# Layers 6, 9 and 12 of a 12-layer decoder rebuilt, with the shared expert's third group of tokens moved in front of the experts

## The chip, the cores and the metric

The kernel runs on one core of a Trainium2 chip. The metric is device microseconds from launch to end. Before the change the median of three runs was 3086.62 us (3083.37 to 3091.7).

## The reference

The model carries 2048 tokens of width D = 256 in fp32 through twelve layers, each `x = _layernorm(x + layer(x))`, of three kinds in turn: self-attention or a state space model, cross-attention, feed-forward. The change rebuilds three of the four feed-forward layers:

```python
# layer 6 (index 5)
def ternary_quantize(w):
    threshold = 0.7 * jnp.mean(jnp.abs(w), axis=-1, keepdims=True)
    q = jnp.where(w > threshold, 1.0, jnp.where(w < -threshold, -1.0, 0.0)).astype(w.dtype)
    return w + jax.lax.stop_gradient(q - w)
q_weight = ternary_quantize(weight)
return jnp.einsum('bsi,oi->bso', x, q_weight) + bias
...
# layer 9 (index 8), 1024 hidden
gate_up = jnp.einsum('bsh,oh->bso', h_shard, w_gate_up)
gate, up = jnp.split(gate_up, 2, axis=-1)
h = jax.nn.silu(gate) * up
out = jnp.einsum('bsi,hi->bsh', h, w_down)
...
# layer 12 (index 11), E = 8 experts of H = 352, C = 2048 / 8 = 256 slots each
probs = jax.nn.softmax(xt @ Wg, axis=-1)
eidx = jnp.argmax(probs, axis=-1)
gate = jnp.take_along_axis(probs, eidx[:, None], 1)[:, 0]
oh = jax.nn.one_hot(eidx, E, dtype=jnp.int32)
pos = (jnp.cumsum(oh, axis=0) * oh).sum(-1) - 1
keep = pos < C
flat = jnp.where(keep, eidx * C + pos, E * C)
xd = jnp.zeros((E * C, d), x.dtype).at[flat].set(xt, mode='drop')
h = jax.nn.silu(jnp.einsum('ecd,edh->ech', xd, W1)) * jnp.einsum('ecd,edh->ech', xd, W3)
oe = jnp.einsum('ech,ehd->ecd', h, W2).reshape(E * C, d)
out = jnp.take(oe, jnp.minimum(flat, E * C - 1), axis=0)
out = out * (gate * keep.astype(x.dtype))[:, None]
shared = jax.nn.silu(xt @ sw1) * (xt @ sw3) @ sw2
return (out + shared).reshape(b, sl, d)
```

## The kernel before

Names count from 0, so layers 6, 9 and 12 are the functions `l5_*`, `l8_*` and `l11_*`. The tokens lie in SBUF as `m.x`, 16 tiles (NT) of 128 tokens with 256 values each, or four groups (GROUPS) of four tiles. Every layer is a stage. For each stage there is one program for each engine (`l5_pe`, `l5_act`, `l5_dve`, the pool functions, a sync function where the stage has DMAs of its own), written by hand in the order in which the engine is to do it. The engines meet by semaphores alone: `L.after(name, n)` is the wait until `name` has counted n in this stage, `L.s(name)` the semaphore that an instruction counts up. A stage starts on an engine when that engine is through with the stage before and `x_written` of the stage before has come to 16. The weights of stage n+1 are loaded by SP (SyncE) when stage n starts, into the half of the weight buffer that stage n does not use. PSUM has eight banks, `m.flat(0)` to `m.flat(7)`, of 128x512 fp32.

**Layer 6** (`l5_*`). DVE makes the ternary weight at the start of the stage (lines 1363 to 1388, eight steps, in two halves of 128x256), PE turns it (L1339), ACT copies it. Then a loop over eight pairs of tiles: ACT copies x, PE turns it with two transposes, ACT copies the turned tile, PE makes four products of 128x256 and adds the bias by a row of ones (`pe_proj`), DVE adds the residual and takes the statistics, POOL raises the variance to the power -1/2 (L207), DVE writes x (L239).

**Layer 9** (`l8_*`). A loop over the four groups. ACT copies the group's x (L3086, `act_group_copy`), PE turns it (L3094, 8 transposes), ACT copies the turn (L3101). Then eight chunks (FI) of 128 hidden units: `gate_up` (L3169, four products of 128x512 in PSUM), ACT's Tanh, two DVE scalar_tensor_tensor that make silu(gate) * up from it (L3201, L3204), and `down` (L3176, four products of 128x256), one chunk behind. At the end of a group DVE's `dve_norm4` (L3108 to L3125) adds the residual, normalizes and writes x tile by tile; the next group's copy waits for that.

**Layer 12** (`l11_*`). First a loop over the four groups, each with turn (L3094), router logits (L1969), the shared expert's gate and up in three chunks (CHUNKS: 128, 128 and 96 hidden units, L1956) and down (L1982), with Tanh on ACT and `l11_hidden` on DVE (L2049, L2052), and the sum with x into `m.sh` (L2072). Behind the last group DVE routes (L2079 to L2109): expert and rank of each token by a prefix sum, for which PE makes two small products (L1987, L1988). POOL then scatters x into the DRAM buffer `slot_x` with 16 indirect DMAs (L2137), one for a tile. SP loads the rows of an expert (256 slots, 256 KB) when the scatter has landed. The eight experts run in a loop over four pairs: turn of the rows (L1998), copy (L2036), gate and up, down (L2011), copy of the output by DVE (L2117), its store into `slot_y` by a DMA of POOL's queue. SP keeps a ring of two experts' weights (four DMAs an expert) and loads expert e+2 when PE is through with e. Then POOL gathers the rows back with 16 indirect DMAs (L2148), and DVE combines them with `m.sh` (L2126) and normalizes pairs of tiles (`dve_norm_tail`), with POOL's root between. The end of the kernel is one store of `m.x`, 2 MB (L3982). These are the lines that close a pair of experts on DVE:

```python
            dve.wait_ge(*L.after("slot_y_ready", e + 1))
            dve.tensor_copy(m.ys[:, j].rearrange("p h d -> p (h d)"), m.flat(4)).then_inc(L.s("slot_y_kept"), 1)

        for j in range(2):
            dve.wait_ge(*L.after("slot_y_out%d" % j, 16 * (i + 1)))
```

## Time and profile before

| | us |
|---|---|
| median of three runs | 3086.62 |
| lowest and highest of the three | 3083.37, 3091.7 |
| own time of the profiled execution | 3094.38 |
| its span (first to last instruction) | 3092.3 |
| PE busy | 2610.2 (84%) |
| DVE busy | 1824.7 (59%) |
| ACT busy | 1171.9 (38%) |
| POOL busy | 837.5 (27%) |
| mean granted clock of TensorE | 0.90 |

The profile is of one execution. Engines are PE (TensorE's matmuls), PEld (its weight loads, which overlap), DVE (VectorE), ACT (ScalarE), POOL (GpSimd) and SP (SyncE); SPq is SP's instruction queue where it issues DMAs. Busy shares are means over twelve stages with different limits, so they say little of one stage; the stages lie one behind another, and the rows further down are of the stretches of three of them and of the one ahead of layer 6 (`l4_*`). The granted clock is a share of 2.4 GHz: 0.50 is 1.2 GHz. In the rows of the windows the busy time and count of PE, PEld, DVE, ACT and POOL follow on each other in this order; in those of a timeline a row holds one instruction or a run of like ones, and the bracket tells how long the engine had waited ahead of it and for what.

### The profile page before, as it was taken

The page shows a single profiled execution, that of the slowest core. Times are in us where ns is not written, and L with a number is a line of the kernel's source. Part 1 is how long each engine was busy: PE and PEld are TensorE (multiplying, and loading weights), DVE is VectorE, ACT ScalarE, POOL GpSimd, SP SyncE. Part 2 cuts the span into 40 slices and gives each one's busy share as a digit, 9 for nine tenths or more (in the row PEclk, how much of TensorE's full clock was granted, in tenths as well). Part 3 has the DMA queues.
Part 4 walks back from the last instruction along what each step waited for, and adds up shares of the span by engine and source line. Part 5 has one row for each costly group of instructions (what it writes and reads, how often), then busy time and mean ns, then how long its engine had stood idle before and what let it go on. Part 6 is the DMA issues. An engine that isn't in the chain of part 4 may idle for free.

```text
span 3092.3 us, 58221 instructions
## 1 busy us (share of the span) xinstructions
PE 2610.2 (84%) x23322; PEld 1658.5 (54%) x23322; DVE 1824.7 (59%) x3225; ACT 1171.9 (38%) x1980; POOL 837.5 (27%) x913
## 2 busy tenths in 40 slices
PE   7868489888977999999999979999877889787581
PEld 4546267565644566666666654544444456565361
DVE  3765434683534899998999944555433246581223
ACT  4454200443512666666666630111211135561010
POOL 1343200210111565666665520000000012130203
PEclk9878679998957999999999989999989899797796
DMA  2010820000002333333333330000000010001031
GB/s 81 2 34 11 228 62 15 17 17 19 17 7 93 114 107 108 105 104 104 109 109 105 92 108 6 1 3 1 1 18 0 0 41 18 20 3 56 34 125 61
DMA packets 101486, 166.41 MB, mean 54 GB/s; under 512 B 23090, under 2 KB 54548, under 8 KB 99988
## 3 DMA queue, kind: packets, MB, share of 16 engines
q1 hardware_dynamic: 98292, 153.98, 16.9%
q0 software_dynamic: 2944, 8.92, 0.9%
q8 instruction: 179, 2.93, 0.4%
q14 instruction: 71, 0.58, 0.1%
HBM read 144.63 MB, written 11.53 MB: 51 GB/s over the span
## 4 chain that ended last, share of the span: by engine, by line
PE 63%; issue 11%; DVE 10%; ACT 4%; DMA 3%; POOL 3%; SPq 1%; DVEq 0%; POOLq 0%; ACTq 0%
PE banks L2387 7%; PE banks L2347 7%; PE banks L2342 7%; PE banks L2768 5%; PE banks L1713 4%; PE banks L1956 3%; PE banks L2782 3%; PE banks L2376 2%; PE banks L3504 2%; PE banks L2834 2%; PE banks L2362 2%; PE banks L3468 2%; PE banks L3488 2%; PE banks L3453 1%; PE banks L373 1%
## 5 line engine op out<-in xcount | busy, mean ns | idle before, releaser
L2481 DVE SCALAR_TENSOR_TENSOR work<-banks,weights,work 128x496 f32<-128x496 f32 (+2 forms) x408 | 297.8, 732 | 68.9 <-ACT work L2440 48.4
L2387 PE MATMUL banks<-work 128*128 128x256 f32 x1024 | 248.6, 386 | 1.0 <-DVE work L2570 1.0
L2347 PE MATMUL banks<-work,weights 128*128 128x512 f32 x512 | 242.6, 596 | 3.4 <-ACT work L2445 3.4
L2342 PE MATMUL banks<-work,weights 128*128 128x512 f32 x512 | 242.8, 597 | 0.1
L2624 POOL TENSOR_TENSOR work<-work 128x512 f32<-128x512 f32 x128 | 184.2, 1439 | 139.1 <-PE banks L2376 137.2
L2635 POOL TENSOR_TENSOR work<-work 128x512 f32<-128x512 f32 x124 | 170.7, 1377 | 116.1 <-ACT work L2460 116.0
L2387 PEld LDWEIGHTS banks<-work 128*128 128x128 f32 x1024 | 184.3, 190 | 26.0 <-issue 1.0
L2968 DVE TENSOR_TENSOR work<-banks,weights 128x1024 f32<-128x1024 f32 x96 | 116.7, 1222 | 124.0 <-PE banks L2768 124.0
L2347 PEld LDWEIGHTS banks<-work,weights 128*128 128x128 f32 x512 | 98.0, 192 | 127.3 <-issue 123.2
L2607 POOL TENSOR_TENSOR work<-work 128x512 f32<-128x512 f32 x128 | 144.6, 1130 | 55.4 <-DMA work<-decay_rows 55.2
L2440 ACT ACTIVATE work<-banks,weights 128x512 f32<-128x512 f32 x128 | 98.9, 772 | 134.2 <-PE banks L2342 134.1
L2529 DVE TENSOR_SCALAR work<-work 128x512 f32<-128x512 f32 x128 | 138.6, 1083 | 2.5 <-POOL work L2607 2.5
L2342 PEld LDWEIGHTS banks<-work,weights 128*128 128x128 f32 x512 | 97.2, 191 | 70.3 <-issue 64.0
L2570 DVE TENSOR_TENSOR work<-work 128x512 f32<-128x512 f32 x128 | 128.8, 1006 | 4.4
L3519 ACT COPY work<-banks 128x1024 f32<-128x1024 f32 x64 | 64.7, 1012 | 171.7 <-PE banks L3468 171.7
L3588 POOL TENSOR_SCALAR work<-work 128x1 f32<-128x1 f32 x96 | 21.4, 223 | 396.2 <-DVE work L3577 396.2
L3169 PE MATMUL banks<-work,weights 128*128 128x512 f32 x256 | 124.2, 633 | 4.7 <-ACT work L3101 4.7
L3539 DVE TENSOR_REDUCE work<-banks 128x16 f32<-128x1024 f32 x64 | 78.2, 1221 | 71.3 <-PE banks L3460 64.6
L3072 POOL TENSOR_TENSOR work<-work,mhalf 128x1 f32<-128x1 f32 x16 | 8.8, 552 | 403.8 <-DVE work L3006 403.8
L2561 DVE SCALAR_TENSOR_TENSOR work<-work,weights,banks 128x256 f32<-128x256 f32 x256 | 110.8, 473 | 9.9 <-PE banks L2376 1.4
L1713 PE MATMUL banks<-work 128*128 128x256 f32 x512 | 113.6, 386 | 3.0 <-DVE work L1823 3.0
L1956 PE MATMUL banks<-work,weights 128*128 128x256 f32 (+3 forms) x288 | 97.4, 498 | 15.7 <-DVE work L2052 9.7
(459 smaller groups left out, 5469.2 us busy)
## 6 DMA issues: line engine op xcount, KB each, us to landing
weights<-in_mamba_in SPq DMA_DIRECT2D x128, 258.5 KB, 3.2
work<-decay_rows SPq DMA_DIRECT2D x256, 128.0 KB, 2.9
weights<-in_mamba_out SPq DMA_DIRECT2D x128, 129.0 KB, 2.1
work<-in_moe_w1v SPq DMA_DIRECT2D x12, 768.0 KB, 13.6
weights<-in_moe_w SPq DMA_DIRECT2D x16, 352.0 KB, 3.7
work<-in_moe_w SPq DMA_DIRECT2D x12, 384.0 KB, 15.4
work<-work SPq DMA_DIRECT2D x16, 272.0 KB, 4.0
work<-work SPq DMA_DIRECT2D x32, 68.0 KB, 2.1
```

Source lines behind the costliest of these rows:

```text
L1713: ins = pe.matmul(m.flat(T % 8)[:, 0:D], m.big[:, T % 2, q * P:(q + 1) * P], m.yw[:, q, :], start=(q == 0), stop=(q == NS - 1))
L1956: ins = pe.matmul(m.flat(2 * side + c % 2)[0:rows, 0:width], w[:, k, at:at + rows], moving[:, k, :], start=(k == 0), stop=(k == 1))
L2342: ins = pe.matmul(X, ring[:, 0, k, :], m.xsT[:, k, g, :], start=(k == 0), stop=(k == 1))
L2347: ins = pe.matmul(G, ring[:, 1, k, :], m.xsT[:, k, g, :], start=(k == 0), stop=(k == 1))
L2387: ins = pe.matmul(m.flat(6 + t // 2)[:, (t % 2) * D:(t % 2 + 1) * D], of_tile(m.h4[:, n % 4, :], t), m.wos[:, n % 2, :], start=(c == 0 and ...
L2481: ins = dve.scalar_tensor_tensor(y3[:, :, shift:S], x3[:, :, 0:S - shift], tap[:, 3 - shift:4 - shift], y3[:, :, shift:S], ALU.mult, ALU.add)
L2529: dve.tensor_scalar(m.ed[:, n % 8, :], m.ed[:, n % 8, :], 0.0, None, ALU.min).then_inc(L.s("capped"), 1)
L2570: dve.tensor_tensor(m.h4[:, n % 4, :], m.h2, m.g2[:, n % 5, :], ALU.mult).then_inc(L.s("hid4_kept"), 1)
L2607: pool.tensor_tensor(m.ed[:, n % 8, :].rearrange("p (t e i) -> p t e i", t=4, e=2), m.rows[:, n % 4, :].rearrange("p (t e i) -> p t e i", ...
L2624: pool.tensor_tensor(m.sx[:, n % 3, :].rearrange("p (t e i) -> p t e i", t=4, e=2), m.ed[:, n % 8, :].rearrange("p (t e i) -> p t e i", t= ...
L2635: pool.tensor_tensor(acc, acc, m.sq[:, n % 2, :], ALU.add).then_inc(L.s("sq_summed"), 1)
L2768: ins = pe.matmul(m.flat(n % 2), m.weff[:, kk, 6 * (q % 4) + k, :], m.xsT[q // 4 % 2][:, kk, :], start=(kk == 0), stop=(kk == 1))
```

## The change

**Layer 6.** The ternary weight is no longer made in the stage but in the one before, in the weight buffer of layer 6, which is loaded by then: DVE's part behind step 6 of `l4_dve`, the four turns by PE and the copy by ACT at step 11. The stage itself works by groups of four tiles: turns straight from `m.x` (`quad_turn`, `quad_take`), 12 products of 128x256 a group, and the residual, statistics and write of a whole group (`quad_residual` with one instruction of 128x1024, `quad_stats`, `quad_write` one group late), one POOL root a group (`quad_pool`).

**Layer 9.** The loop over groups is written out, and the chunks run on across its borders: chunk n of 32. The turn of the next group stands behind chunks 1, 3 and 5 of the first group, the residual and norm of a group beside the next group's chunks. ACT's Tanh and two DVE instructions a chunk become ACT's Silu and one DVE tensor_tensor. The hidden units have two buffers in place of eight.

**Layer 12.** All four turns and logits come first, and their results are kept (`m.xsT` holds all groups). SHARED_FIRST = 3 groups of the shared expert stand in front of the experts and the fourth behind them. The routing is in two parts around the first two hidden pieces of group 0, with PE's two small products between chunks 2 and 3 of that group. The experts are written out: the turn of expert e+1's rows stands between gate-up and down of expert e, with two sets of banks for turned rows and outputs; SP stores the output rows, and DVE waits for the store of two experts before. Silu replaces Tanh here too. The gathers have a semaphore for four tiles each, and combining goes tile by tile, with the write of tile T-1 behind the statistics of tile T. The final store is cut into four DMAs of 512 KB.

```diff
@@ l4_pe, l4_act, l4_dve
+        if t == 11:
+            pe.wait_ge(*L.after("ternw_ready", 1))
+            pe.wait_ge(*L.after("fill_kept", 8 * GROUPS))
+            for k in range(2):
+                for h in range(2):
+                    ins = pe.transpose(m.flat(4)[:, (k * 2 + h) * P:(k * 2 + h + 1) * P], m.next.w["l5_tern"][:, h, k * P:(k + 1) * P], m.ident[:])
+            ins.then_inc(L.s("ternT_ready"), 1)
...
+        if t == 11:
+            act.wait_ge(*L.after("ternT_ready", 1))
+            act.copy(m.next.w["l5_ternT"], m.flat(4).rearrange("p (k o) -> p k o", k=2)).then_inc(L.s("ternT_kept"), 1)
...
+        if t == 6:
+            l5_ternary(dve, m.next, L)
@@ l5_dve
-    with dve.Fori(0, NT // m.chains) as r:
-        i = m.chains * r
-        dve_residual_norm(dve, m, L, i, "y_ready", lambda j: m.proj(j)[:, 0:D])
+    for g in range(GROUPS):
+        quad_residual(dve, m, L, g, 4 + 2 * (g % 2))
+        quad_stats(dve, m, L, g)
+        if g >= 1:
+            quad_write(dve, m, L, g - 1)
+    quad_write(dve, m, L, GROUPS - 1)
@@ l8_pe
+    turn(0)
+    for n in range(GROUPS * FI):
+        gate_up(n)
+        if n >= 1:
+            down(n - 1)
+        if n in (1, 3, 5):
+            turn(n // 2 + 1)
+    down(GROUPS * FI - 1)
@@ l8_dve
-            dve.scalar_tensor_tensor(m.sg[:, c % 2, :], m.th[:, c % 2, :], 1.0, m.flat(c % 2), ALU.add, ALU.mult)\
-               .then_inc(L.s("silu_ready"), 1)
-            dve.wait_ge(*L.after("silu_ready", FI * g + c + 1))
-            dve.scalar_tensor_tensor(m.hT[:, c, :], m.sg[:, c % 2, :], 0.5, m.flat(2 + c % 2), ALU.mult, ALU.mult)\
-               .then_inc(L.s("h_kept"), 1)
+        dve.tensor_tensor(m.hT[:, n % 2, :], m.sg[:, n % 2, :], m.flat(2 + n % 2), ALU.mult).then_inc(L.s("h_kept"), 1)
@@ l11_sync
+    for e in range(E11):
+        if e + 2 < E11:
+            sp.wait_ge(*L.after("slot_x_T", e + 1))
+            rows(e + 2)
+            sp.wait_ge(*L.after("slot_y_ready", e + 1))
+            weights(e + 2)
+        sp.wait_ge(*L.after("slot_y_kept", e + 1))
+        sp.dma_start(y_out[e], m.ys[:, e % 2]).then_inc(L.s("slot_y_out%d" % (e % 2)), 16)
@@ l11_pe
+    def shared(g):
+        n0 = l11_block("shared", g)
+        if g == SHARED_FIRST:
+            pe.wait_ge(*L.after("slot_y_kept", E11))
         for c in range(NC):
+            l11_gate_up(pe, m, L, n0, c, w["l11_sw1"], w["l11_sw3"], m.xsT[:, g], 512)
+            if g == 0 and c == 1:
+                places()
...
+    for g in range(SHARED_FIRST):
+        shared(g)
+    slot_rows(0)
+    for e in range(E11):
+        expert(e)
+    for g in range(SHARED_FIRST, GROUPS):
+        shared(g)
@@ l11_dve
+    experts_of_tokens()
+    hidden(0, 0, 512)
+    hidden(0, 1, 512)
+    slots_of_tokens()
+    hidden(0, 2, 512)
+    shared_sum(0)
...
+    for T in range(8):
+        combine(T)
+    shared_sum(GROUPS - 1)
+    for T in range(8, NT):
+        combine(T)
+    core_write(dve, m, L, NT - 1)
@@ the end of the kernel, SP
-            sp.wait_ge(*plan[-1][1].after("x_written", NT))
-            sp.dma_start(out.rearrange("(t p) d -> p t d", p=P), x_sb[:, :, :]).then_inc(s_out, 16)
+            for g in range(GROUPS):
+                sp.wait_ge(*plan[-1][1].after("x_written", 4 * g + 4))
+                sp.dma_start(out.rearrange("(t p) d -> p t d", p=P)[:, 4 * g:4 * g + 4, :], x_sb[:, 4 * g:4 * g + 4, :]).then_inc(s_out, 16)
```

The three listings below give the order of one engine's instructions: line, operation, written operand, read operands, size of one, count. The first is PE in layer 12 before, the body of the loop over the groups (L1964), the two small products, and the head of the loop over pairs of experts (L1990).

```order
L3094 MATMUL banks<-ident,work 128x128 x8
...
L1969 MATMUL banks<-weights,work 128x8 x8
L1956 MATMUL banks<-work,weights 128x512 x8
...
L1956 MATMUL banks<-work,weights 96x512 x4
L1982 MATMUL banks<-weights,work 128x256 x4
...
L1987 MATMUL banks<-work,weights 128x128
L1988 MATMUL banks<-work,weights 128x128
...
L1998 MATMUL banks<-ident,work 128x128 x4
```

The same place after the change, from the second pair of turns to the first expert's down, where L1959 is a turn of x, L1966 the logits, L1945 gate and up, L1991 the shared expert's down, L2003 a turn of an expert's rows and L2024 an expert's down.

```order
L1959 MATMUL banks<-ident,x 128x128 x8
L1966 MATMUL banks<-weights,work 128x8 x16
L1945 MATMUL banks<-work,weights 128x512 x8
L1972 MATMUL banks<-work,weights 128x128
L1973 MATMUL banks<-work,weights 128x128
L1945 MATMUL banks<-work,weights 96x512 x4
L1991 MATMUL banks<-weights,work 128x256 x12
L1945 MATMUL banks<-work,weights 128x512 x8
L1945 MATMUL banks<-work,weights 96x512 x4
L1991 MATMUL banks<-weights,work 128x256 x12
L1945 MATMUL banks<-work,weights 128x512 x8
L1945 MATMUL banks<-work,weights 96x512 x4
L1991 MATMUL banks<-weights,work 128x256 x12
L2003 MATMUL banks<-ident,work 128x128 x4
L1945 MATMUL banks<-work,weights 128x256 x8
L1945 MATMUL banks<-work,weights 96x256 x4
L2003 MATMUL banks<-ident,work 128x128 x4
L2024 MATMUL banks<-weights,work 128x256 x6
```

The routing's two products (L1972, L1973) moved from behind the last shared group into the first, and 36 shared instructions a group now stand three times between them and the first expert's rows (L2003); the turn of the second expert stands ahead of the first expert's down. The third listing is DVE in the stage ahead of layer 6, behind step 6: the write of tile 5, the ternary weight and the residual of tile 6.

```order
L3648 TENSOR_SCALAR x<-work 128x256
L4004 SCALAR_TENSOR_TENSOR weights<-weights 128x512
L4006 TENSOR_REDUCE weights<-weights 128x2
L4008 TENSOR_SCALAR weights<-weights 128x2
L4010 TENSOR_SCALAR weights<-weights 128x2
L4012 TENSOR_SCALAR weights<-weights 128x256 x2
L4016 TENSOR_SCALAR weights<-weights 128x256 x2
L4020 TENSOR_TENSOR weights<-weights 128x512
L4022 TENSOR_TENSOR weights<-weights 128x512
L4024 TENSOR_TENSOR weights<-weights 128x512
L3631 TENSOR_TENSOR work<-banks,x 128x256
```

Before, L3648 was followed at once by L3631 there; the eleven instructions of L4004 to L4024 came from the start of layer 6, where they stood as halves of 128x256.

## Rows read from the trace of the kernel before

**Rows 1.** The page: the head of the profile.

```profile
span 3092.3 us, 58221 instructions
```

**Rows 2.** Windows: length, busy (x) by engine, PEclk, DMA share, GB/s.

```profile
872.00:946.00 74.00, 60.28 (x135) 32.94 (x136) 27.35 (x108) 12.37 (x34) 9.40 (x17) 0.50 0.03 7
...
2293.00:2331.00 38.00, 37.60 (x116) 21.83 (x115) 10.99 (x16) 4.78 (x8) 0.00 (x0) 1.00 0.00 0
...
2284.00:2503.00 219.00, 183.64 (x544) 105.68 (x544) 62.61 (x137) 27.58 (x44) 4.04 (x4) 0.91 0.02 6
...
2794.00:2902.00 108.00, 91.43 (x288) 57.90 (x288) 21.98 (x40) 16.37 (x28) 0.30 (x1) 0.81 0.12 40
...
2934.00:3030.00 96.00, 75.14 (x320) 60.35 (x320) 25.41 (x56) 13.88 (x32) 5.83 (x8) 0.92 0.33 109
...
3052.00:3092.00 40.00, 0.00 (x0) 0.00 (x0) 22.41 (x88) 0.00 (x0) 9.15 (x16) 0.50 0.16 52
```

**Rows 3.** Timeline, layer 6's start: start, length, instructions [wait before, releaser].

```profile
872.67 0.76 DVE L1363 SCALAR_TENSOR_TENSOR work<-weights 128x256 f32<-128x256 f32 x2
...
877.56 1.08 PE L1339 MATMUL banks<-ident,work 128*128 128x128 f32 x4 [7.47 <-DVE work L1388]
```

**Rows 4.** Timeline, layer 9: first chunks, one later chunk, end of the first group.

```profile
2287.80 9.80 PE L3169 MATMUL banks<-work,weights 128*128 128x512 f32 x16 [1.16 <-ACT work L3101]
...
2304.32 3.60 PE L3169 MATMUL banks<-work,weights 128*128 128x512 f32 x8
...
2307.76 1.89 PE L3176 MATMUL banks<-weights,work 128*128 128x256 f32 x8
...
2332.72 1.42 DVE L3108 TENSOR_TENSOR work<-banks,work 128x256 f32<-128x256 f32 x4 [2.09 <-PE banks L3176]
...
2338.83 1.04 ACT L3086 COPY work<-x 128x1024 f32 x1 [9.64 <-DVE x L3125]
```

**Rows 5.** Timeline, layer 12: turn and logits of the first group.

```profile
2795.61 1.97 PE L3094 MATMUL banks<-ident,work 128*128 128x128 f32 x8 [7.43 <-ACT work L2019]
...
2798.74 3.58 PE L1969 MATMUL banks<-weights,work 128*128 128x8 f32 x16 [1.16 <-ACT work L3101]
```

**Rows 6.** Timeline and line L2137, layer 12: from the routing to the first expert.

```profile
2906.85 0.64 PE L1988 MATMUL banks<-work,weights 128*128 128x128 f32 x2
...
2909.30 0.17 DVE L2109 TENSOR_SCALAR work<-work 128x16 uint32<-128x16 f32 x1
...
L2137 POOL DMA_INDIRECT slot_x<-x,work x16: 959/963/1115, 2910.3 to 2929.5; - x16
...
2934.61 1.11 PE L1998 MATMUL banks<-ident,work 128*128 128x128 f32 x4 [27.12 <-DMA work<-slot_x]
```

**Rows 7.** Timeline, layer 12: gate-up of expert 1, DVE at expert 2.

```profile
2948.29 5.44 PE L1956 MATMUL banks<-work,weights 128*128 128x256 f32 x24 [0.75 <-ACT work L2036]
...
2963.56 0.42 DVE L2049 SCALAR_TENSOR_TENSOR work<-work,banks 128x256 f32<-128x256 f32 x1 [6.51 <-DMA slot_y<-work]
```

**Rows 8.** Timeline and L2148, layer 12: last copy, gathers, final store.

```profile
3025.52 0.69 DVE L2117 COPY work<-banks 128x512 f32<-128x512 f32 x1 [1.32 <-PE banks L2011]
...
L2148 POOL DMA_INDIRECT work<-slot_y,work x16: 945/949/1051, 3030.2 to 3049.2; - x16
...
3084.34 0.40 SPq L3982 DMA_DIRECT2D out_x<-x  x1
```

**Rows 9.** Timeline, DVE in the stage ahead of layer 6.

```profile
807.68 1.23 DVE L3539 TENSOR_REDUCE work<-banks 128x16 f32<-128x1024 f32 x1 [1.04 <-PE banks L3460]
```

**Rows 10.** Groups by line: count, busy us, mean ns, idle before.

```profile
L2445 ACT ACT_TABLE_LOAD x32 | 41.1, 1283 | 0.6
```

**Rows 11.** DMA issues of layer 12: count, KB each, median us to landing.

```profile
weights<-in_moe_w2b SPq DMA_DIRECT2D x8, 96.0 KB, 4.9
```

**Rows 12.** Timeline, behind layer 9: DVE beside a memset of POOL.

```profile
2503.13 2.08 DVE L1510 TENSOR_SCALAR work<-ident,weights 128x128 f32<-128x128 f32 x2
...
2503.16 1.91 POOL L3659 MEMSET work<- 128x2176 f32 x1 [1.60 <-DVE x L3125]
```

More of the change, by code:

```diff
@@ new lines, in l5_pe, with product @@
+    w = m.w
+    def product(g):
+        at = 4 + 2 * (g % 2)
+        pe.wait_ge(*L.after("xsT_kept", g + 1))
+        if g >= 2:
+            pe.wait_ge(*L.after("r_kept", g - 1))
+        for q in range(4):
+            out = m.flat(at + q // 2)[:, (q % 2) * D:(q % 2 + 1) * D]
+            for k in range(2):
+                pe.matmul(out, m.xsT[:, g, k, q * P:(q + 1) * P], w["l5_ternT"][:, k, :], start=(k == 0), stop=False)
+            ins = pe.matmul(out, m.ones_row[0:1, :], w["l5_b"][0:1, :], start=False, stop=True)
+        ins.then_inc(L.s("y_ready"), 1)
@@ L2024, in l11_act @@
         for c in range(NC):
             rows = CHUNKS[c][1]
-            act.wait_ge(*L.after("gu_ready", NC * g + c + 1))
-            act.activation(m.th[0:rows, c % 2, :], m.flat(c % 2)[0:rows, :], ACT.Tanh, scale=0.5).then_inc(L.s("tanh_ready"), 1)
-        act.wait_ge(*L.after("shared_kept", g + 1))
+            pe.wait_ge(*L.after("h_kept", n0 + c + 1))
+            for h in range(2):
+                ins = pe.matmul(m.flat(4 + e % 2)[:, h * D:(h + 1) * D], m.hT[0:rows, c, h * P:(h + 1) * P],
+                                ring[0:rows, 1408 + c * D:1408 + (c + 1) * D], start=(c == 0 and h == 0),
+                                stop=(c == NC - 1), skip_group_check=True)
@@ L2056, in l11_dve, with take_rows @@
+    def take_rows(e):
+        act.wait_ge(*L.after("slot_x_T", e + 1))
+        act.copy(m.xdT[:, e % 2].rearrange("p k t -> p (k t)"), m.flat(6 + e % 2)).then_inc(L.s("slot_xT_kept"), 1)
+    take_rows(0)
+    for e in range(E11):
+        hidden(l11_block("expert", e), 2 * P)
+        if e + 1 < E11:
+            take_rows(e + 1)
+    for g in range(SHARED_FIRST, GROUPS):
+        hidden(l11_block("shared", g), 512)
 def l11_dve(dve, m, L):
@@ L2064, in then, with hidden @@
         dve.wait_ge(*L.after("route_step", done[0]))
-    dve.memset(m.zeros, 0.0).then_inc(L.s("zeros_ready"), 1)
-    with dve.Fori(0, GROUPS) as g:
-        for c in range(NC):
-            l11_hidden(dve, m, L, NC * g + c, c, 512)
+    def hidden(n, c, width):
+        rows = CHUNKS[c][1]
+        dve.wait_ge(*L.after("silu_ready", n + c + 1))
+        dve.tensor_tensor(m.hT[0:rows, c, 0:width], m.sg[0:rows, c % 2, 0:width], m.flat(2 + c % 2)[0:rows, 0:width], ALU.mult)\
+           .then_inc(L.s("h_kept"), 1)
@@ new lines, in l11_dve @@
+    hidden(0, 2, 512)
+    shared_sum(0)
+    for g in range(1, SHARED_FIRST):
+        for c in range(NC):
+            hidden(l11_block("shared", g), c, 512)
+        shared_sum(g)
+    for e in range(E11):
+        for c in range(NC):
+            hidden(l11_block("expert", e), c, 2 * P)
+        dve.wait_ge(*L.after("slot_y_ready", e + 1))
+        if e >= 2:
+            dve.wait_ge(*L.after("slot_y_out%d" % (e % 2), 16 * (e // 2)))
+        dve.tensor_copy(m.ys[:, e % 2].rearrange("p h d -> p (h d)"), m.flat(4 + e % 2)).then_inc(L.s("slot_y_kept"), 1)
@@ new lines, in l8_pe @@
+    turn(0)
+    for n in range(GROUPS * FI):
[5 more added lines that the diff above has]
+    down(GROUPS * FI - 1)
+def l8_act(act, m, L):
+    quad_take(act, m, L, 0, 6)
+    for n in range(GROUPS * FI):
+        act.wait_ge(*L.after("gu_ready", n + 1))
+        if n >= 2:
+            act.wait_ge(*L.after("h_kept", n - 1))
+        act.activation(m.sg[:, n % 2, :], m.flat(n % 2), ACT.Silu).then_inc(L.s("silu_ready"), 1)
+        if n in (1, 3, 5):
+            quad_take(act, m, L, n // 2 + 1, 6)
```

543 lines of the change are left out of this document (293 added, 250 removed).

## The prediction

> **What bounds the kernel now.** The span is 3092.3 us [rows 1], in one profiled execution whose own time is 3094.4 us; the median of the three runs shown is 3086.6, so 7.8 us lower. I read the windows first, stage by stage, since the change touches three of twelve stages. The stage of `l5_*` takes 74 us at a granted clock of 0.50, which is 1.2 GHz from start to end; that of `l8_*` 219 us at 0.91; that of `l11_*` 298 us with the store, from 2794 to the end, where TensorE is busy in two stretches and idle in the rest [rows 2]. Where `l8_*` is in full swing TensorE never rests and the clock is 1.00, so 2.4 GHz.
>
> Then the timeline. In `l5_*` DVE first makes the ternary weights, 4.8 us from 872.67, while PE waits 7.5 in all, and 16 tiles then take the 68 us up to the end of the window [rows 2, 3]. In `l8_*` eight 128x512 instructions are followed by eight of 128x256 3.44 us later, 0.43 us each, and the narrow ones take half of that, so that a chunk is 5.16 us of stream. A group of four tiles is followed by norm, copy, turn and copy, 6.1 us and more from the end of PE's product to the copy, and the first 16 wide instructions of the stage take 9.80 us where 6.8 would do: 3.0 us of low clock [rows 4]. In `l11_*` each group starts with a turn of 1.97 us and logits of 3.58 [rows 5], then comes the routing, the 7 us from the last shared product at about 2902 to 2909.3, and a scatter of 16 DMAs, issued from 2910.3 to 2929.5, 1.28 us apart, with PE idle 27.1 us until its rows are back [rows 6]. Of the experts every second waits 6.5 us for a store of rows, so eight take 92 us, 2934.61 to 3026 [rows 6 to 8]. Behind them stand the store, 16 gathers 1.27 us apart, 32 us of combining by DVE and POOL alone, and one store of 2 MB from 3084.34 to the end [rows 2, 8].
>
> **The change, part by part.**
>
> *`l5_*`.* The ternary weights leave the stage. The rest: first turn and copy 3.4 us (0.2 wait, 2.0 turn, 1.2 copy and wait; the second turn lies beside the copy); 16 tiles of six instructions at 0.213, 20.5; two further turns at 1.2, 2.4; 3.0 of low clock at the start, as [rows 4]; and a tail of 6.4, which is the group tail now, 6.1 from 2332.72 to 2338.83 [rows 4], and 0.3 because the write of the group before stands beside POOL's square root. Sum 35.7 against 72.8, so **-37.1**. Bounds: if the clock stays at 0.50 as now, 17.5 more; if no low clock at all, 3.0 less.
>
> *`l4_*`.* Its DVE takes the ternary work after tile 5's write, eleven instructions, most twice as wide, for which I take 5.2 us where it takes 4.8 now. DVE has 1.04 us of rest there before its next maximum [rows 9], and all that PE, ACT and POOL do next waits for it: +4.2. Four turns on PE and one copy on ACT at step 11, between product and exponential: +0.5. **+4.7**; bounds +1.2 (later rests take most of it up) and +7.
>
> *`l8_*`.* Start 2.8, low clock 3.0, 32 chunks at 5.16 165.1, three turns in the stream 3.5, the wait for the last h 0.8, tail 6.4: 181.6 against 219, so **-37.4** (-33 to -40). Silu replaces Tanh and one DVE instruction; both engines had time, and the residual and write of a group now lie beside PE's next group. A first Silu needs one table load, 1.28 us [rows 10]; it stands behind the copy and beside the first chunk, 3.4 us or more of PE. The Exp of the next attention stage needs one too, behind its wait: **+1.3**, at most 2.6.
>
> *`l11_*`.* I count from 2794.4. Four turns and four logits at the low clock, 22.2, with waits **23**. Three groups in front: each 24 instructions at 0.427 and 24 at 0.213, 15.4; two small products 1.0; low clock 2.2: PE is through at **72.3**. Beside this run two gate-up chunks (up to 32), DVE's routing, held behind the second hidden piece, and the scatter: first DMA at 37 (32, a hidden piece 1.5, the routing behind the second small product 2.6 as from 2906.85 to its last instruction, 0.9 to the first DMA), last ends at 57, landed 59.4, rows of expert 0 loaded at **62.5** [rows 6]. So the scatter is hidden with 10 us to spare; with two in front PE would stand at 57 and wait 5.5. An expert is 24 instructions of gate and up and 12 of down at 0.213 and four turns, 0.6, in all 8.25 us without gaps (24 take 5.44 with their latency [rows 7]), where eight took 92: turn and copy 1.6, then eight less the last turn 65.4, **139.3**. SP stores y now and DVE waits only for the store two experts back. SP issues four weight loads and the last lands 4.9 us after its issue [rows 11], some 6.8 us after the expert that frees the ring, against 8.25: hidden, with 1.4 in hand. Copy and store of the last y 4.2, as 3025.52 to 3030.23 less the POOL issue [rows 8]: 143.5. Gathers 20.0 (3030.2 to 3049.2 and one more), since POOL does the same: **163.5**; the fourth shared group, 15.4 from 140.5, lies beside them. POOL reaches its first square root only now, 1.1; then DVE is the bound: 22.4 us busy in 40 for 16 tiles [rows 2], 1.4 each, 1.6 with the steps between, 14 tiles 22.4, the edges 1.9, the fourth group's sum 1.7: **190.6**. The last quarter of the store 4.2, between 2.0 (a quarter of what the whole takes) and 7.9 (the whole), nearer the first as it moves 512 KB. Sum 194.8 against 297.9: **-103.1**. Bounds: -115 (full clock in the first 23 us gives 8.5, quicker combining 3) and -80.
>
> The sum is -171.6: 3094.4 becomes 2922.8, and at the median 3086.6 - 171.6 = **2915 us**.
>
> A rule on the first 23 us. Turns and logits ran at 1.2 GHz in all four groups [rows 5], and I price them so. The Trainium skill, TensorE: Matmul & The Clock Gate, Part 4, says that turns by TensorE don't count as activity for the clock; by that rule the stretch stays low, and the trace agrees so far. Without it the sum would be 8.5 us lower.
>
> **The rivals.**
>
> *The experts wait for their loads (0.13).* The ring's next weights are asked for when an expert ends, and 1.4 us in hand are few with the y store and the rows beside them. If the transfers set the pace as slowly as the pairs do now, 11.5 an expert, six to eight experts cost 3.3 more each: up to +26, 2941 us. Against it: 1.6 MB an expert moved at 109 GB/s on average with DMA busy a third of the time [rows 2].
>
> *`l5_*` stays at 1.2 GHz (0.10).* It is the one stage that never left it. 17.5 us more: 2933. Against it: its pauses between tiles are gone, and `l8_*` rises within its first 16 instructions [rows 4].
>
> *The scatter is not hidden, so that the third group in front buys nothing (0.05).* It used to run while DVE was idle; now DVE multiplies beside it. In this trace two DVE instructions of 128x128 took 2.08 us from 2503.13, and POOL's memset of 1.91 ran from 2503.16 [rows 12]: DVE stood for most of it, since two of 128x256 with two inputs take 0.76 [rows 3]. If each of the 11 or so DVE instructions beside the scatter delayed it by its length, 10 us, PE would just begin to wait; the same at the gathers costs 3. At twice that, +10: 2928.
> The Trainium skill, SBUF — State Buffer, "two separate sides", says that DVE and GpSimd share a port pair as a lock, taken by DVE in a two-port mode or with two SBUF inputs, and that GpSimd cannot write DMA descriptors meanwhile. By that rule the new neighbours, which read PSUM and one SBUF tile, do not lock; only the first two combines beside the gathers do, 1.0 us.
>
> *The clock falls to 1.2 GHz in all three stages (0.02).* Then every matmul stream doubles: 25 us in `l5_*`, 169 in `l8_*`, 46 of shared groups and 66 of experts, 306 us more, less 8 counted, and 8 where the fourth group outgrows the gathers: 2915 + 306 = 3221, slower. It decides from 56% of that stream (171.6 of 306). For it: the 0.50 of `l5_*`. Against it: 1.00 wherever PE is kept full [rows 2].
>
> *More than forecast (0.10).* Full clock in the first 23 us, short store, little lost in `l4_*`: 2899.
>
> **How the numbers follow.** The forecast has 0.59, itself 2905 to 2928. With the experts' and `l5_*`'s case on one side and the quicker one on the other, and 4 us for the spread of the runs, the range is **2890 to 2948**, which leaves out 2 in 10 or less. No change within 0.3%, which is about what a measurement can tell, would need every gain given back but 9 us: 0.01. Slower 0.02, faster 0.97.
>
> **What would show each step.** Right: `l5_*` some 36 us long with a clock over 0.8; the chunk of `l8_*` at 5.1 to 5.2 with no gap between groups; in `l11_*` no wait of PE for slot_x before the first expert, experts 8.3 us apart, PE's fourth shared group beside the gathers, DVE 1.6 us a tile behind them, and a last store of some 4 us. Wrong: PE waiting for weights between experts; a scatter with DMAs over 1.27 us apart; a `l4_*` longer by over 7 us. The prediction is wrong as a whole if the three stages give back less than 140 us.

## The result and the profile after

The changed kernel takes 2915.8 us (median of four runs, 2914.23 to 2919.94) against 3089.15 us, a ratio of 0.9443 with a 95% interval of 0.9425 to 0.9462. The profiled execution took 2914.8 us, the one of before 3094.4. The windows below are of the profile after: the stages of `l4_*`, `l5_*` and `l8_*`, then four stretches of `l11_*` (turns and logits, three shared groups, the experts, the tail).

```profile
span 2912.9 us, 57252 instructions
```

```profile
718.50:875.10 156.60, 132.83 (x1877) 88.32 (x1877) 73.38 (x139) 68.97 (x105) 14.53 (x33) 0.89 0.07 18
875.10:913.00 37.90, 31.81 (x128) 20.30 (x128) 17.95 (x56) 4.05 (x4) 4.75 (x4) 0.91 0.06 14
2254.70:2432.50 177.80, 170.81 (x544) 101.17 (x544) 39.69 (x88) 24.46 (x37) 4.04 (x4) 0.99 0.02 8
2724.00:2744.00 20.00, 19.72 (x96) 19.63 (x94) 0.00 (x0) 4.79 (x8) 0.00 (x0) 0.50 0.64 213
2744.00:2793.00 49.00, 49.00 (x147) 27.96 (x148) 14.64 (x47) 6.95 (x11) 15.51 (x16) 0.95 0.16 55
2794.00:2860.00 66.00, 65.47 (x316) 55.62 (x316) 15.78 (x34) 13.77 (x32) 0.00 (x0) 1.00 0.47 150
2883.00:2909.00 26.00, 0.00 (x0) 0.00 (x0) 21.48 (x62) 0.00 (x0) 17.47 (x33) 0.50 0.22 70
```

Layer 6 was 73 us at 0.50 and is 38 at 0.91; layer 9 was 219 at 0.91 and is 178 at 0.99; in layer 12 the experts keep PE at 65.5 of 66 us, where they had 75 of 96 [rows 2]. The next rows are of the timeline after: layer 6's first tile, then layer 9's start and end, then layer 12.

```profile
878.32 1.03 PE L1351 MATMUL banks<-weights,work 128*128 128x256 f32 x4
...
879.28 0.69 PE L1352 MATMUL banks<-weights,ones_row 1*128 1x256 f32 x2
...
879.90 1.13 PE L1351 MATMUL banks<-weights,work 128*128 128x256 f32 x4
...
881.59 1.13 PE L1351 MATMUL banks<-weights,work 128*128 128x256 f32 x4
...
2256.98 8.83 PE L3223 MATMUL banks<-work,weights 128*128 128x512 f32 x16 [1.16 <-ACT work L3954]
...
2423.07 3.62 PE L3233 MATMUL banks<-weights,work 128*128 128x256 f32 x16
...
2426.72 1.22 DVE L3961 TENSOR_TENSOR work<-banks,x 128x1024 f32<-128x1024 f32 x1 [2.13 <-PE banks L3233]
...
2757.92 1.11 POOL L2195 DMA_INDIRECT slot_x<-x,work  x1 [34.59 <-DVE work L2142]
...
2793.25 0.60 PE L2003 MATMUL banks<-ident,work 128*128 128x128 f32 x4
...
2863.70 1.00 POOL L2200 DMA_INDIRECT work<-slot_y,work  x1 [85.69 <-DMA slot_y<-work]
...
2884.43 0.41 DVE L3648 TENSOR_SCALAR x<-work 128x256 f32<-128x256 f32 x1 [9.53 <-POOL work L3656]
...
2908.65 0.41 DVE L3648 TENSOR_SCALAR x<-work 128x256 f32<-128x256 f32 x1 [0.77 <-POOL work L3656]
```

PE turns the first expert's rows (2793.25) with no wait, where it waited 27.1 us [rows 6]; experts follow each other 8.21 us apart; gathers start 3.6 us behind the last product of the experts; and DVE, which had combined two tiles beside them, then waits 9.5 us for POOL, whose roots stand behind all its gathers.

I take a stage from SP's first weight load in it to that of the next, layer 12 from its zeroing store to the end of the span. So cut, the two profiles differ by:

| | before | after | difference | predicted |
|---|---|---|---|---|
| layer 5 (`l4_*`) | 153.2 | 156.6 | +3.4 | +4.7 |
| layer 6 (`l5_*`) | 72.8 | 37.9 | -34.9 | -37.1 |
| layer 9 (`l8_*`) | 219.0 | 177.8 | -41.2 | -37.4 |
| layer 10 (`l9_*`) | 154.8 | 153.7 | -1.1 | +1.3 |
| layer 12 and the store | 297.5 | 188.8 | -108.7 | -103.1 |
| stages that the change leaves alone | | | +3.1 | 0 |
| span | 3092.3 | 2912.9 | -179.4 | -171.6 |

A single profile fixes a stage no closer than a few us, as the granted clock falls and rises at other places from one kernel's profile to the next. The four kernels below that leave layer 12 as the change has it (bias_together, ternary_back, ternary_step9, silu_undone) spend 184.8 to 186.4 us on it, so the change's own 188.8 is the longest of five, and its gain there may be 2 to 4 us more than the table says.

### The profile page after: what moved, and what is told of

Same layout as the page of the kernel before. It is cut to its first block, busy times and chain, and to the rows that moved or that the text cites. A ratio compares the mean times of both kernels' runs of the same rounds, so it can differ in the third digit from the quotient of the medians.

```text
span 2912.9 us, 57252 instructions
## 1 busy us (share of the span) xinstructions
PE 2553.6 (88%) x23322; PEld 1637.0 (56%) x23322; DVE 1777.9 (61%) x3078; ACT 1159.2 (40%) x1939; POOL 833.7 (29%) x909
## 4 chain that ended last, share of the span: by engine, by line
PE 72%; DVE 10%; issue 3%; ACT 3%; POOL 2%; DMA 2%; SPq 1%; DVEq 0%; POOLq 0%; ACTq 0%
PE banks L2438 8%; PE banks L2398 7%; PE banks L2393 7%; PE banks L2819 5%; PE banks L1701 4%; PE banks L3223 4%; PE banks L2833 3%; PE banks L1945 3%; PE banks L2427 2%; PE banks L2885 2%; PE banks L3570 2%; PE banks L2413 2%; PE banks L3233 2%; PE banks L3534 2%; PE banks L3554 2%
## 5 line engine op out<-in xcount | busy, mean ns | idle before, releaser
L2398 PE MATMUL banks<-work,weights 128*128 128x512 f32 x512 | 242.5, 596 | 4.1 <-ACT work L2496 4.1
L2393 PE MATMUL banks<-work,weights 128*128 128x512 f32 x512 | 243.3, 598 | 0.1
L3223 PE MATMUL banks<-work,weights 128*128 128x512 f32 x256 | 116.7, 600 | 1.2 <-ACT work L3954 1.2
L2496 ACT ACTIVATE work<-banks 128x512 f32<-128x512 f32 x128 | 76.4, 597 | 86.8 <-PE banks L2398 86.4
```

The lines of the kernel that those rows point to most:

```text
L2393: ins = pe.matmul(X, ring[:, 0, k, :], m.xsT[:, k, g, :], start=(k == 0), stop=(k == 1))
L2398: ins = pe.matmul(G, ring[:, 1, k, :], m.xsT[:, k, g, :], start=(k == 0), stop=(k == 1))
L3223: ins = pe.matmul(m.flat(2 * side + n % 2), w["l8_gu"][:, k, side * 1024 + c * P:side * 1024 + (c + 1) * P], m.xsT[:, g, k, :], start=(k = ...
```

## The experiments

Every kernel starts from the changed one. Each ratio is to the kernel before, timed with it; a stage's length is that of the profile. Ratios differ by more than their intervals say: bias_together is 11.4 us shorter than the change by its profile and 14.5 by its ratio, where the stage that it edits gives 3.2. So what an edit is worth is read from its stage.

**Two groups in front (split2).**

```diff
-SHARED_FIRST = 3
+SHARED_FIRST = 2
```

> Two groups of the shared expert in front and two behind, all else as in the change. Theory A (the tail has room): PE is through with the second group some 55 us after the start of layer 12, the rows of expert 0 are there only at about 61, so PE waits some 6.5 us for slot_x; the experts then end about 9 us earlier than with three in front (137 becomes 128 us from the start). Behind them two groups take 31 us on PE, to 160, gathers end at 151, so DVE starts its 16 tiles only at about 155.5 and all 16 stand behind: layer 12 takes 186 us against 189.6, 3 to 4 us faster than with three in front. Theory B (a filled wait is a gain): the third group was free in front and its place behind was free too, so two in front is slower by the wait, 6.5 us.

Ratio 0.9408 (0.9384 to 0.9432), layer 12 187.4 us. Two PE rows of its timeline, the first expert's turn and its gate and up:

```profile
2783.51 1.11 PE L2003 MATMUL banks<-ident,work 128*128 128x128 f32 x4 [4.30 <-DMA work<-slot_x]
2785.29 8.29 PE L1945 MATMUL banks<-work,weights 128*128 128x256 f32 x24 [0.67 <-ACT work L2074]
```

PE waits 4.3 us, and the wait costs more than itself: the clock falls, and 24 instructions take 8.29 us instead of 5.45. Still the kernel is not slower, 1.4 us less in layer 12 (both kernels came to the first chunk 20.6 us after the first turn, so the two compare like for like): experts end 7.4 us earlier (9 were expected), and the tail takes most of that back, as DVE can begin to combine only behind the second shared group (157 us behind the first turn, 149 in the change). Theory B, 6.5 us slower, falls; of theory A the order holds, with 1.4 in place of 3 to 4, which is less than one profile can tell from nothing.

**Four groups in front (split4).** SHARED_FIRST = 4, and the sum of the fourth group leaves the middle of the combining.

> All four groups of the shared expert in front, none behind. Both theories: no wait for slot_x (9 us in hand became 24), experts end 15.5 us later, the sum of the fourth group (1.4 us of DVE) leaves the tail: layer 12 takes 203 to 204 us against 189.6, 14 us slower. If it is less than 8 slower, the gathers did cover less of the fourth group than the trace seems to show.

Ratio 0.9478 (0.9448 to 0.9508), layer 12 199.3 us, 10.5 more. Of the missing 3.5 us 3.1 are the clock's: here PE came to the first chunk 17.5 us after its first turn, in the change after 20.6, since the first of the logits still ran at 2.4 GHz (16 in 1.91 us where the change's took 3.42). Against bias_together and silu_undone, where PE comes to the first chunk after 17.5 us too, it is 14. The first of the windows holds 16 turns, from 2717.18 to 2720.65, behind a wait of 6.16 us; from then on it is logits and turns in alternation:

```profile
2717.10:2720.70 3.60, 3.52 (x17) 3.52 (x18) 0.27 (x1) 1.01 (x1) 0.03 (x1) 0.50 0.50 174
2720.80:2724.20 3.40, 3.40 (x34) 3.40 (x32) 0.00 (x0) 1.87 (x3) 0.00 (x0) 1.00 1.02 341
2724.30:2734.60 10.30, 10.09 (x48) 9.99 (x48) 0.00 (x0) 1.80 (x5) 0.00 (x0) 0.50 0.72 235
```

It rose with nothing but turns done, and fell again over logits and turns, well ahead of the first chunk.

**Chunks among the turns (chunks_between).**

```diff
     turn(0)
     turn(1)
-    for g in range(GROUPS):
-        logits(g)
-        if g + 2 < GROUPS:
-            turn(g + 2)
+    pe.wait_ge(*L.after("xsT_kept", 1))
+    l11_gate_up(pe, m, L, 0, 0, w["l11_sw1"], w["l11_sw3"], m.xsT[:, 0], 512)
+    logits(0)
+    logits(1)
+    turn(2)
+    turn(3)
+    l11_gate_up(pe, m, L, 0, 1, w["l11_sw1"], w["l11_sw3"], m.xsT[:, 0], 512)
+    logits(2)
+    logits(3)
```

> Two gate-up chunks of group 0 are put among the turns and logits of layer 12 (turns 0 and 1, chunk 1, logits 0 and 1, turns 2 and 3, chunk 2, logits 2 and 3, chunk 3, the two small products); logits use other banks. Theory A (the clock follows wide products, so turns and logits behind one run at 2.4 GHz): the stretch up to the end of chunk 2 and the logits takes 22 to 24 us instead of 30, three groups end some 7 us earlier (70 becomes 63), the scatter starts at about 31 us instead of 34.6, layer 12 is 6 to 8 us shorter. Theory B (turns and narrow products let the clock fall again wherever they stand): the granted clock of the stretch stays near 0.5, the chunks run at 0.86 an instruction too, gain between 2 and -4 us.

Ratio 0.9412 (0.9388 to 0.9437), layer 12 183.3 us, 5.5 less. Its PE rows:

```profile
2729.50 3.60 PE L1945 MATMUL banks<-work,weights 128*128 128x512 f32 x8
2732.94 3.80 PE L1967 MATMUL banks<-weights,work 128*128 128x8 f32 x32
2736.59 3.44 PE L1960 MATMUL banks<-ident,x 128*128 128x128 f32 x16
2739.87 3.60 PE L1945 MATMUL banks<-work,weights 128*128 128x512 f32 x8
2743.30 3.92 PE L1967 MATMUL banks<-weights,work 128*128 128x8 f32 x32
...
2747.50 6.55 PE L1945 MATMUL banks<-work,weights 128*96 128x512 f32 x8 [0.28 <-ACT work L2069]
```

Two groups' logits take 3.8 us, 0.12 an instruction instead of 0.21: they have no low clock of their own. Yet the turns behind them are slow again and the chunk behind the last logits takes 6.55 in place of 3.6. The clock in windows:

```profile
2726.10:2729.40 3.30, 3.30 (x16) 3.30 (x17) 0.27 (x1) 1.01 (x1) 0.00 (x0) 0.50 0.48 168
2729.50:2736.20 6.70, 6.70 (x40) 4.79 (x39) 0.69 (x1) 3.08 (x4) 0.00 (x0) 1.00 1.00 300
2736.30:2739.60 3.30, 3.30 (x17) 3.30 (x17) 0.00 (x0) 1.20 (x2) 0.00 (x0) 0.50 1.04 379
```

It is up over chunk and logits, down over the turns, up again for the second chunk and its logits, and down from 2746.6 to 2753.3. Both rises stand at the end of turns and just ahead of a chunk, both falls near the end of logits, so the run doesn't show that the chunk is what brings the clock up; what it shows is two stretches at the high clock, where the change had none and split4 a shorter one. The 5.5 us lie between the theories (6 to 8, and up to 2), and part of them is luck. From the first turn to the end of three groups this order takes 64.4 us, and 63.9 in best below; the eight profiles of the old order with three groups in front take 65.9 to 69.9, the change 69.9. So the order is worth 1.5 to 6 us.

**Weights loaded twice (double_loads).**

```diff
+        sp.dma_start(m.again[:, j, 0:704], w1[e]).then_inc(done, 16)
+        sp.dma_start(m.again[:, j, 704:1408], w3[e]).then_inc(done, 16)
         sp.dma_start(ring[:, j, 0:704], w1[e]).then_inc(done, 16)
```

> Each expert's two largest weight loads are issued twice, the first time into a spare buffer, and the expert waits for both: 704 KB more an expert, 2.3 MB in 8.2 us. Theory A (the loads have little in hand, about 1.4 us): the last load lands some 3 to 5 us later, PE waits 2 to 4 us at each of experts 2 to 7, 12 to 24 us more in all. Theory B (the transfers have much in hand and DMA busy shares of under a half mean what they say): PE waits under 0.5 us an expert, under 3 us in all.

Ratio 0.9435 (0.9407 to 0.9463). With two thirds more bytes of weights the last load lands 6.2 us after its issue in place of 4.4, PE waits for it 0.2 to 0.55 us at four of six experts, and all experts together take 2.4 us more. Theory B: in the change the last load is there 2.2 us ahead of its use (issued at 2804.4, needed at 2811.05), where I gave it 1.4. The change's experts are not bound by their loads; with two thirds more bytes they begin to be.

**The tail by fours (quad_tail).**

```diff
-    for T in range(NT):
-        core_rstd(pool, m, L, T)
+    for T in range(NT):
+        if T == 12:
+            rstd(0)
...
+    for g in range(GROUPS - 1):
+        combine(g)
+    shared_sum(GROUPS - 1)
+    dve.wait_ge(*L.after("shared_kept", GROUPS))
+    combine(GROUPS - 1)
+    quad_write(dve, m, L, GROUPS - 1)
```

> The tail of layer 12 by groups of four tiles: four combining instructions, statistics and write of a group together, one root of POOL for four tiles, and the first of these roots in front of the last four gathers; the rest as in the change. Theory A (the tail is bound by the order, 1.57 us a tile behind the last gather): DVE does group 0 at 14 and group 1 at 9 us before the gathers end, and only groups 2 and 3 with their writes remain behind them; layer 12 takes 179 to 181 us in place of 189, 9 us less. Theory B (DVE reading two SBUF operands beside the gathers holds up POOL): gathers stand over 1.35 us apart instead of 1.25, their end moves out by 2 us or more, the gain is under 6 us.

Ratio 0.9370 (0.9343 to 0.9397), layer 12 174.6 us, 14.2 less, with the same 20.6 us to the first chunk as in the change. Rows of POOL and DVE in its tail:

```profile
2875.61 1.06 POOL L2205 TENSOR_TENSOR work<-work,mhalf 128x4 f32<-128x4 f32 x1
2876.87 1.01 POOL L2210 DMA_INDIRECT work<-slot_y,work  x1 [0.19 <-issue]
...
2880.80 0.96 POOL L2210 DMA_INDIRECT work<-slot_y,work  x1 [0.30 <-issue]
```

```profile
2876.74 1.54 DVE L3993 TENSOR_SCALAR x<-work 128x256 f32<-128x256 f32 x4
2878.39 1.67 DVE L2152 SCALAR_TENSOR_TENSOR work<-work 128x256 f32<-128x256 f32 x4
```

Group 0 is written and group 2 combined while the gathers still run. A tile costs DVE 1.27 us (1.67, 1.41, 0.38 and 0.17 for four, and 1.4 for their write) where it cost 1.57 with the steps one by one: I had left out that second gain. Theory A, and more.

**The bias together (bias_together).**

```diff
+        for q in range(4):
+            ins = pe.matmul(out[q], m.ones_row[0:1, :], w["l5_b"][0:1, :], start=False, stop=True, skip_group_check=True)
```

> Layer 6: the four bias products of a group (one row of ones against the bias) stand behind the group's eight products of 128x256 instead of two behind every four; no product is added or left out. Theory A (each change between 128-row and 1-row products costs a weight load that is not overlapped, 0.2 us, two a tile): a group loses 6 of 8 changes, 1.2 us, the layer 4.5 to 5 us of its 38 to 39. Theory B (a 1-row product itself is slower than 0.213): the layer keeps its length within 1 us.

Ratio 0.9396 (0.9375 to 0.9418); layer 6 takes 34.7 us, while the change's takes 37.9 to 39.3 in the profiles of this study. Two rows of its second group:

```profile
877.93 3.62 PE L1351 MATMUL banks<-weights,work 128*128 128x256 f32 x16
881.48 1.99 PE L1354 MATMUL banks<-weights,ones_row 1*128 1x256 f32 x8
```

A group takes 5.47 us from 877.93 to the next turn at 883.40, and 6.64 in the change (885.89 to 892.53): 1.2 us each, as theory A says. The layer as a whole shows 3.2 to 4.6, as the low clock at its start is of other length in each profile.

**The ternary weight back in layer 6 (ternary_back)** and **behind step 9 (ternary_step9).**

```diff
-        if t == 6:
-            l5_ternary(dve, m.next, L)
...
 def l5_dve(dve, m, L):
+    l5_ternary(dve, m, L)
```

> The ternary weight is made at the start of layer 6 again, with the new instructions and beside the first two turns; layer 5 is freed of it. Theory A (layer 5 pays for it nearly what layer 6 gains, since DVE is its pace-maker): layer 6 is 4 to 6 us longer (first product at 7.5 us instead of 3.3, and some low clock), layer 5 some 5 us shorter where the clock runs alike, the sum within 2 us of the change. Theory B (moving it was worth what PE waited, 7.5 us): layer 6 is 7 us longer and layer 5 under 2 us shorter, the sum over 5 us worse.

Ratio 0.9461 (0.9429 to 0.9493). Layer 5 takes 146.3 us, 6.6 less than the 152.9 of its best like profile, but layer 6 takes 49.1, 9.8 to 11.2 more. The sum is 3 to 5 us worse than in the profiles with some 152.9 for layer 5, 0.9 worse than in the change's and 2.2 better than in double_loads, where layer 5 took 158.5; so what the move is worth in all stays open. What layer 6 pays has a cause that neither theory had. Windows, first this kernel's at the start of layer 6 (860.1) and later up to the end of the low clock, then the change's (start 875.1):

```profile
860.10:865.10 5.00, 3.65 (x16) 3.25 (x16) 4.72 (x11) 2.03 (x2) 0.00 (x0) 0.50 0.43 99
865.10:870.10 5.00, 4.21 (x10) 2.38 (x10) 0.06 (x1) 0.59 (x1) 0.00 (x0) 0.50 0.00 0
...
867.00:882.60 15.60, 15.59 (x35) 9.46 (x36) 2.81 (x8) 0.98 (x1) 0.00 (x0) 0.50 0.00 0
```

```profile
875.10:880.10 5.00, 5.00 (x23) 4.29 (x24) 0.00 (x0) 2.03 (x2) 0.00 (x0) 0.70 0.41 99
880.10:885.10 5.00, 5.00 (x19) 2.86 (x19) 0.00 (x0) 0.00 (x0) 0.00 (x0) 1.00 0.00 0
```

Both stages begin at 1.2 GHz. In the change PE is busy without a break and the clock is 1.00 from 880 on; with the ternary weight in the stage PE rests 1.3 and 0.8 us in the first two windows, and the 15.6 us of unbroken work behind them run at 0.50, up to 22.7 us into the stage. In the change and the eleven versions without such a rest the clock rose 2.9 to 5.9 us into it.

```diff
-        if t == 6:
+        if t == 9:
             l5_ternary(dve, m.next, L)
```

> The ternary weight is made behind step 9 of layer 5 in place of step 6; in the trace DVE rests 4.6 us ahead of the residual there. Theory A (it is the place that costs): layer 5 is 3 to 5 us shorter than with step 6 where the clock runs alike, so 153 to 155 against 158.5 and some 149 against 152.5. Theory B (the work is late for whatever follows wherever it is put): no difference over 1 us.

Ratio 0.9449 (0.9426 to 0.9471), layer 5 152.9 us, as with step 6 (152.5 to 158.5): by its length theory B. But up to the residual of tile 10 it is ahead as theory A has it, 116.96 us into the stage where quad_tail, with step 6, needs 120.57. Then the clock falls. The windows are of the same part of the stage, 111 to 121 us into it, first here, then in quad_tail:

```profile
824.40:834.60 10.20, 9.25 (x106) 6.54 (x104) 3.98 (x9) 2.24 (x3) 0.79 (x2) 0.50 0.01 2
```

```profile
830.10:840.30 10.20, 9.26 (x146) 6.46 (x148) 5.05 (x10) 4.87 (x8) 1.35 (x3) 1.00 0.23 56
```

So DVE's rest was filled, worth 3.6 us, and a stretch of low clock took it back. Whether it comes with the place or with this one profile isn't shown.

**Tanh back in layer 9 (silu_undone).**

```diff
-        act.activation(m.sg[:, n % 2, :], m.flat(n % 2), ACT.Silu).then_inc(L.s("silu_ready"), 1)
+        act.activation(m.th[:, n % 2, :], m.flat(n % 2), ACT.Tanh, scale=0.5).then_inc(L.s("tanh_ready"), 1)
```

> Layer 9 alone gets its Tanh and two DVE instructions a chunk back, in the new order of chunks. Theory A (Silu frees DVE time that nobody waited for, the stream is PE's): layer 9 is within 1.5 us of 177.8. Theory B (the second DVE instruction delays h beyond PE's next chunk where the residual and statistics of a group stand between): PE waits at some chunks of groups 1 to 3, layer 9 is 3 to 8 us longer.

Ratio 0.9440 (0.9423 to 0.9458), layer 9 178.5 us, 0.6 more. Theory A: the 41 us come from the rest of the rebuild, all but 0.6. How they divide among its parts (chunks that run on across the groups, turns straight from `m.x`, the norm of a group in whole) no run shows.

**DVE beside the scatter (dve_beside_scatter).**

```diff
             hidden(l11_block("shared", g), c, 512)
+            if g == 1:
+                for n in range(2):
+                    dve.tensor_tensor(m.spare[:, 2 + 2 * c + n], m.spare[:, 0], m.spare[:, 1], ALU.add)
```

> Six more DVE instructions of 128x512 that add two SBUF tiles (into a spare buffer, nothing reads them), two behind each hidden piece of group 1, while the scatter is issued. Theory A (what was added beside the scatter costs POOL nothing): its DMAs stay 1.27 us apart, 19.1 us from first to last start. Theory B (DVE and POOL take turns when DVE reads two SBUF operands, the rival that I gave 0.05 made strong): the scatter's first to last start grows by 2 to 4 us, or the DVE instructions take over 1 us each in place of about 0.7.

One run, 2906.3 us. Its timeline has, three times:

```profile
2762.20 1.29 DVE L2173 TENSOR_TENSOR work<-work 128x512 f32<-128x512 f32 x2
2762.52 1.20 POOL L2201 DMA_INDIRECT slot_x<-x,work  x1 [0.30 <-issue]
```

The DMA beside a pair takes 1.15 to 1.27 us instead of 0.96, and the scatter 19.85 from first to last start (2749.54 to 2769.39) instead of 19.1. So 3.9 us of such DVE work cost POOL 0.75, neither nothing nor 2 to 4, and the scatter had 9 us in hand. The Trainium skill (SBUF — State Buffer, "two separate sides") has DVE, when it reads two SBUF inputs, and a GpSimd instruction that reads SBUF exclude each other from a shared port pair, each for the whole of its instruction. Here three DMAs become 0.19 to 0.31 us longer beside pairs of 1.28 us, a fifth of what DVE is busy: they collide, but one is not held up for as long as the other runs.

**Three edits together (best)**, and **the same with two groups in front (best_split2)**. The first has chunks_between, quad_tail and bias_together in one.

> The change with three edits of these runs together: the chunks among turns and logits, the tail by groups of four tiles, the bias products together. Theory A (they lie in different stretches and add up): layer 12 some 169 us (174.6 less 5.5), layer 6 some 34.5, in all 22 us less than the change, 2893 us or a ratio to before of 0.936 to 0.938. Theory B (a shorter front uncovers something: the rows of expert 0 or the fourth group come late): a wait of PE for slot_x ahead of the first expert, and the gain in layer 12 is 14 us or less.

Ratio 0.9333 (0.9317 to 0.9348), 2885.6 us; layer 12 takes 168.6 us, layer 6 34.5, no wait of PE for slot_x. Theory A by the stages, and by the profile's span, 21.8 us below the change's; the median is 7 us below the 2893 expected, and the ratio below its 0.936 to 0.938. Below the change by a clear interval.

> As the version with the three edits together, but with two groups of the shared expert in front and two behind. Theory A (what the third group in front is worth is set by the tail: in the short tail DVE does two groups of tiles beside the gathers, and a second shared group behind the experts takes this time away): PE waits 8 us for slot_x, the first expert runs at the low clock, experts end 3 us earlier (127 us from the first turn), DVE's last hidden piece is at 155 and 26 us of combining stand behind it: layer 12 takes 179 to 181 us against 168.5, 11 us slower. Theory B (the tail does not care, as in the comparison of two and three in the change's own tail, 1.4 us apart): within 3 us.

Ratio 0.9375 (0.9347 to 0.9402), layer 12 177.2 us: 8.6 more, where 11 were expected, so theory B falls. Its first expert, and DVE's first combining:

```profile
2772.51 1.11 PE L2008 MATMUL banks<-ident,work 128*128 128x128 f32 x4 [6.36 <-DMA work<-slot_x]
...
2774.29 7.48 PE L1948 MATMUL banks<-work,weights 128*128 128x256 f32 x24 [0.68 <-ACT work L2092]
```

```profile
2869.96 1.66 DVE L2169 SCALAR_TENSOR_TENSOR work<-work 128x256 f32<-128x256 f32 x4
```

In the version with three in front DVE combines two groups of tiles beside the gathers; here all four stand behind the second shared group. POOL's root ahead of the last four gathers now waits 13.5 us for DVE, but that isn't what costs: DVE goes from its first combining to its last write (2891.55) with no rest for a gather. What the third group in front is worth is set by the tail: next to nothing in the change (1.4 us the other way), 8.6 us here.

## Why the prediction was right, and where it was not

The sign, the mechanisms and the sum held; that 2915 met the median to a microsecond is partly luck. The median of before is now 3089.15, 2.5 us above the 3086.6 that I subtracted from, so between medians the gain is 173.4 us for 171.6; between the two profiles, against which the sum was made, it is 179.6, 8 more. Within it layer 9 and layer 12 were forecast too small and layer 6 too large.

*Layer 6, -37.1 for -34.9.* The six instructions of a tile at 0.213 (20.5 us) were the mis-sized term: they take 1.66 us a tile, 26.6 in all, because each change to and from the one-row bias products adds 0.2 us (bias_together). What made up for it is the low clock at the start, of which there is next to none behind the turns, as PE never rests there. That the clock rises, which I had to argue, is half of the gain, by the 17.5 us of the bound that I gave: ternary_back shows that a break at the start is enough to keep it low up to 22.7 us into the stage.

*Layer 5, +4.7 for +3.4.* One profile can't confirm this. The same code took 152.5 to 158.5 us in the profiles of this study, as the clock dipped in other places; where it dipped as before (chunks_between), it is 158.4 against 153.2, so +5.2. A freed layer 5 was 6.6 shorter. The bound of +1.2 by filling a later rest was not reached by ternary_step9, which filled one and lost the 3.6 us again in low clock.

*Layer 9, -37.4 for -41.2.* No step failed; four terms were each a little high: low clock 2.0 for 3.0 (16 wide instructions in 8.83), three turns 2.6 for 3.5, the last h no wait at all for 0.8 (16 narrow ones run through in 3.62), start and tail 0.8 together. That Silu is not the reason holds (0.6 us).

*Layer 10, +1.3 for -1.1.* The table load is there, 1.28 us ahead of the first Exp, but the stage is no longer for it; silu_undone, where Tanh makes it needless, has 154.5 us. The term is smaller than what a stage of unchanged code moves by.

*Layer 12, -103.1 for -108.7.* Each mark came in the order that was given, and a little earlier. From the first turn, forecast and measured: first chunk 23 and 20.6, three groups 72.3 and 69.9, experts 139.3 and 136.7, last gather ended 163.5 and 160.1, last write 190.6 and 185.7, end 194.8 and 189.5. Half of it is the front. That the scatter and the second expert's wait are hidden is read from the waits that are gone, 27.1 us ahead of the first expert and 6.5 at every second one; no run puts the old order of the experts or of the routing back by itself. I priced turns and logits at 1.2 GHz since all of before ran so; split4 and double_loads show logits at 2.4 GHz, so the low clock was not theirs by nature, and of the 8.5 us that I put on it the best front of this study gives back 6.0 (63.9 for 69.9). The rule of the Trainium skill (TensorE: Matmul & The Clock Gate, Part 4), that turns don't count as activity for the clock, the traces bear out only in part. The clock fell in such stretches; but in split4 it rose at 2720.8, behind a wait of 6.16 us and 16 turns and nothing else, and in layer 6 of the change PE had done only turns since a wait of 2.6 when it rose (the first four products, from 878.32, take 1.03 us, in ternary_back 2.07). What decides where it rises, these runs don't show.

*The rivals.* Experts bound by their loads: not so, since PE never waited for them, and with the bytes up by two thirds it waited 1.4 us in all. Layer 6 staying at 1.2 GHz: not so, though ternary_back shows it near. The scatter: its DMAs stayed 1.27 us apart. The 1.0 us that I put on the first two combines beside the gathers, by the lock on the ports, didn't show either: the gathers beside them took 0.95 us like the others. My statement that two groups in front would make PE wait 5.5 us was right in kind (4.3, and 2.8 of low clock behind), but it stops short: it suggests that the third group is worth that wait, and in this tail it is worth nothing.

## What to carry to other kernels

Work put in front to fill a wait leaves the place where it stood, and has to be weighed there too: count what the tail can hide before and after. A stage that starts at the low clock should give TensorE one unbroken stretch first: what breaks it costs in clock too (2.8 us behind a wait of 4.3, and, where a weight was made late, the larger part of 10 to 11). Norms and roots by groups, with the root's engine served between its DMAs, were worth more than the split.

## What the runs showed of the hardware

Beyond what I had expected: a change between 128-row and one-row products costs 0.2 us that nothing overlaps. Products of 128x8 take 0.12 us at 2.4 GHz and 0.21 at 1.2, as long as one of 128x256 at 2.4 GHz takes. The granted clock in a stage of unchanged code dips in different places from one kernel to the next and moves the stage by up to 6 us (layer 5, 152.5 to 158.5; layer 12, 184.8 to 188.8), which bounds what one profile can say of a term. The clock can rise behind turns alone: 16 of them behind a wait of 6.16 us, and the next logits ran at 2.4 GHz (split4). Six DVE additions of two SBUF tiles, 3.9 us, lengthened the POOL DMAs beside them by 0.75 us in all.
